# Product turns placed in groups of four in the plan of a graph convolution with layer norm

### What does this kernel compute?

```python
Ws = 0.5 * (W + jnp.swapaxes(W, -1, -2))      # W is adj, 8 x 2048 x 2048
A = jax.nn.sigmoid(U @ U.T)
K = Ws * A[None, :, :]
deg = jnp.maximum(K.sum(axis=-1), EPS)
d = jax.lax.rsqrt(deg)
K = K * d[:, :, None] * d[:, None, :]
y = w_scale * jnp.einsum('bnm,bmc->bnc', K, x)
out = _layernorm(x + y, axis=-1)
```

### What was edited?

The position of a product turn g in the plan becomes that of the last turn of its group of four (3, 7, 11, ..., 31). Items that stood between the turns of a group now stand ahead of the group. Nothing else is edited.

```diff
+    GROUP = 4
+
+
     BUILD_AT, BUILD_RATE, FULL_RATE = 12.2, 0.75, 0.5
...
         if products:
-            turns += [(g, 1, "product", -1, g) for g in range(NTURNS)]
+            turns += [(g // GROUP * GROUP + GROUP - 1, 1, "product", -1, g) for g in range(NTURNS)]
             turns += [(HALF_DONE + 1.5, 3, "transpose_y", -1, 0)]
```

### What does the profiler show before the change?

How to read it: one execution, slowest core, us unless ns; L and a number is a source line. 1 busy time by engine, 2 the same in 40 slices (tenths; PEclk the granted TensorE clock), 3 DMA queues, 4 the chain that set the end, 5 groups by cost and what they waited for, 6 DMA issues and landing times.

```text
span 580.0 us, 11620 instructions
## 1 busy us (share of the span) xinstructions
PE 543.9 (94%) x3261; PEld 296.8 (51%) x3264; DVE 429.2 (74%) x1482; ACT 245.6 (42%) x930; POOL 45.5 (8%) x35
## 2 busy tenths in 40 slices
PE   4898999999999999999999999999999999999991
PEld 4566444664456544664356544564446643565430
DVE  3679755987768777886869778697769877697635
ACT  3887322352334434352524434353334524344342
POOL 1000000000120010200111000200102001200120
PEclk9999999999999999999999999999999999999997
DMA  8996689757988589967898689986898689984011
GB/s 251 408 409 174 226 292 287 273 173 275 314 299 275 198 291 305 324 202 253 304 288 290 210 272 316 322 267 195 298 293 296 201 282 313 302 274 124 0 38 36
DMA packets 61893, 147.21 MB, mean 254 GB/s; under 512 B 27312, under 2 KB 27312, under 8 KB 61872
## 3 DMA queue, kind: packets, MB, share of 16 engines
q1 hardware_dynamic: 45296, 135.94, 69.6%
q0 software_dynamic: 2016, 7.34, 4.4%
q10 hardware_dynamic: 14560, 3.67, 2.8%
HBM read 142.74 MB, written 4.19 MB: 253 GB/s over the span
## 4 chain that ended last, share of the span: by engine, by line
PE 83%; DVE 5%; DMA 4%; issue 3%; SPq 3%; ACT 2%; ACTq 1%; DVEq 0%
PE acc L312 41%; PE psT L290 21%; PE psM L303 18%; DMA K<-in_adj_dram 4%; SPq L244 2%; PE psY L321 1%; DVE K L390 1%; ACT psY L616 1%; DVE K L380 1%; ACT K L584 1%; DVE K L478 1%; DVE work L433 1%; DVE K L441 1%; ACTq L645 0%; DVE nwt L403 0%
## 5 line engine op out<-in xcount | busy, mean ns | idle before, releaser
L312 PE MATMUL acc<-K,work 128*64 128x512 f32 x1024 | 266.5, 613 | 9.1 <-DVE work L433 9.1
L380 DVE TENSOR_TENSOR K<-psT,K 128x512 f32<-128x512 f32 (+1 forms) x320 | 193.5, 607 | 108.3 <-PE psT L290 106.8
L584 ACT ACTIVATE K<-psM 128x512 f32<-128x512 f32 (+3 forms) x288 | 151.4, 527 | 263.5 <-PE psM L303 262.9
L390 DVE SCALAR_TENSOR_TENSOR K<-K,A 128x512 f32<-128x512 f32 (+1 forms) x320 | 197.3, 618 | 0.1
L290 PE MATMUL psT<-ident,K 128*128 128x128 f32 x1088 | 176.1, 280 | 3.1 <-DMA K<-in_adj_dram 1.5
L290 PEld LDWEIGHTS psT<-ident,K 128*128 128x128 f32 x1088 | 122.4, 141 | 109.7 <-DVE K L380 66.1
L303 PE MATMUL psM<-ident,K 128*128 128x128 f32 x960 | 154.7, 278 | 2.2 <-ACT K L584 1.5
L303 PEld LDWEIGHTS psM<-ident,K 128*128 128x128 f32 x960 | 109.2, 140 | 67.6 <-ACT K L584 38.1
L312 PEld LDWEIGHTS acc<-K,work 128*64 128x64 f32 x1024 | 54.6, 135 | 70.3 <-issue 56.7
L584 ACT ACTIVATION_READ_ACCUMULATOR K<-psM 128x1 f32 x288 | 56.7, 197 | 0.0
L680 POOL TENSOR_TENSOR work<-work,nmean 128x1024 f32<-128x1024 f32 x7 | 13.3, 1899 | 291.3 <-DVE nmean L452 291.3
(11 more groups left out here) (70 smaller groups left out, 161.6 us busy)
## 6 DMA issues: line engine op xcount, KB each, us to landing
K<-in_adj_dram SPq DMA_DIRECT2D x256, 512.0 KB, 5.9
work<-in_x_dram POOLq DMA_DIRECT2D x7, 512.0 KB, 8.4
work<-in_x_dram ACTq DMA_DIRECT2D x14, 256.0 KB, 5.7
out_dram<-work POOLq DMA_DIRECT2D x7, 512.0 KB, 8.9
work<-in_x_dram SPq DMA_DIRECT2D x2, 256.0 KB, 10.2
K<-in_x_dram SPq DMA_DIRECT2D x1, 512.0 KB, 4.0
out_dram<-K SPq DMA_DIRECT2D x2, 256.0 KB, 2.6
A<-in_L_gnn_U_dram SPq DMA_DIRECT2D x1, 128.0 KB, 3.0
```

The lines of the kernel that those rows point to most:

```text
L312: last = nc.tensor.matmul(acc[h * C:(h + 1) * C, m * SQ:(m + 1) * SQ], xs[:, I * S + r, :], K[:, I, m, r, h, :], start=(I == 0 and r == 0) ...
L380: nc.vector.tensor_tensor(row, psT[:, g % 2, c0:SQ], row, ALU.add).then_inc(sum_done, 1)
L390: nc.vector.scalar_tensor_tensor(row, row, 1.0, A[:, A_AT[s, r]:A_AT[s, r] + SQ - c0], ALU.mult, ALU.mult, accum_out=part[:, I * S + r, J: ...
L584: nc.scalar.activation(square(J, I, c, 0, n), psM[:, g % 2, 0:n], ACT.Copy, accum_out=part[:, J * S + c, at:at + 1]).then_inc(k_low, 1)
```

### How long did it take before?

| | |
|---|---|
| time, median of 3 | 580.57 us (580.24 to 582.94) |
| profiled execution, span | 580.0 us |
| TensorE busy | 543.9 us (94%) |
| VectorE busy | 429.2 us (74%) |
| ScalarE busy | 245.6 us (42%) |
| granted TensorE clock, mean | 0.993 |
| TensorE's share of the chain that ended last | 83% |
| products, L312 | 266.5 us busy, 1024 instructions |
| build transposes, L290 | 176.1 us busy, 1088 instructions |
| mirror transposes, L303 | 154.7 us busy, 960 instructions |
| DMA, mean over the span | 254 GB/s |

### Did it help?

Slower: a run takes 8.4% more time than it did.

The kernel with groups of four takes 631.48 us (median of 4, 628.64 to 638.40) against 581.62 us for the kernel before in the same session: the ratio is 1.0837, 95% interval 1.0788 to 1.0886. About 50 us more, with seven passes that have both products and builds: about 7 us a pass. The profiled execution is the slowest of the four (638.40 us, span 636.6 us), so its rows are read for where the waits stand and not for the total.

A forecast was written before the change was run, and what follows sets the result against it. Bound by TensorE, held to two rows ahead of VectorE at 1.21 us a row. About 68.5 us a pass against 66.9, plus 0.2 for loads, gave +1.8 us seven times, about 12 us: 592 us, range 568 to 608.

The forecast's parts named there:

- The direction: Whole kernel: slower with groups of four, chance 0.63, by +1.8 us a pass, about 12 us over seven passes.
- the reason that VectorE gives: During a 3.58 us group VectorE, with two rows in hand, runs dry about 1.5 us; then TensorE waits row by row.
- The prediction's sum: One pass: builds between groups, 3.58 us for each group and some 4 us for its end, about 68.5 against 66.9 us.
- the prediction's formula: Between two groups, k builds take about 2.0 + 1.21 (k - 3) us, or TensorE's own work where that is more.
- the term for the loads: At the build needing turn 19, one group and two rows behind it, burst loads add an estimated 0.2 us a pass.
- The gain: TensorE's runs of products fall from about 28 to 8 a pass; at about 0.3 us per switch, about 6 us less work.
- The way to the other side: VectorE's residual and scale steps fill the groups' time, half of 6 us stays gained, about 560 us; faster had chance 0.25.

### Why was the prediction wrong: right in its direction, a quarter of the size?

The main cause of the 50 us is twofold, and shown. VectorE's pace costs about 35 us: a group of four products outlasts the two rows that VectorE has in hand. When VectorE multiplied only 128 columns of each row by A, so that a row took about 0.81 us and not 1.21, the grouped kernel took 34 to 35 us less. Late loads cost about 27 us: a build that needs the pieces freed by turns 16 to 19 now arrives before their loads. When each load after the first batch brought only half of its piece, the grouped kernel took 27 to 28 us less. Against these two stands the gain from fewer switches between products and transposes: with both edits together the grouped kernel takes 569.06 us, against 579.27 us with the same edits and the turns single, as before, so about 10 us are left of it.

- **The direction, and the reason that VectorE gives, held.** The prediction said that TensorE can be only two rows ahead, that VectorE runs dry during a group of 3.58 us and that TensorE then waits row by row. The trace shows VectorE dry for 2.11 us at one group (about 1.5 was forecast) and TensorE's next transposes at VectorE's step of 1.21 us. Waits for VectorE, those of the products for the scaled x with them, rose from 9.9 to 28.5 us.
- **The pass without late loads was sized nearly right.** The prediction's sum gave about 68.5 us for a pass. With loads that bring half of each piece, and in a pass whose clock stayed at 1.00, it measured 69.03 us against 66.90 before. Its parts were less right than their sum: six builds between two groups took 6.45 and 6.76 us where the prediction's formula gives 5.63, and four builds 2.28 us where it gives 3.21. The mean over the seven passes is higher: with these loads the groups cost 23.7 us, or 3.4 us a pass where 1.6 were forecast. The mean granted clock of that profiled run was 0.971, against 0.991 for single turns with the same loads, so some passes also lose to the clock.
- **The step that failed is the term for the loads.** The prediction named the right build, the one that needs turn 19, and then set "an estimate of 0.2 us" a pass for it. In one pass TensorE waited 3.02 us there and 0.75 us at the late build that needs turn 31, which now precedes the first group of the next pass. The halved loads took back 27.2 us, or 3.9 us a pass. Less the seven times 0.2 us that were counted, that is about 26 of the 38 us between the 12 that were forecast and the 50 that were measured; the other 12 are the 3.4 us a pass in place of 1.6. The rows before held what was needed: the build began 6.0 us after turn 19, and a load took a median of 5.9 us, so there was almost no slack. The change worked on both sides of it. Turn 24 moved behind the build, so TensorE was there in 4.8 us; and the four loads were issued within 1.7 us, so that the last landed 7.44 us after its issue.
- **The clock was not in the sum at all.** In one pass of the kernel with groups of four, TensorE's granted clock was 0.55 in the first 2.3 us of the group of turns 16 to 19 and 0.50 in the 3.1 us after the load wait: the lower level, 1.2 GHz, against 2.4 GHz nearly everywhere else in the pass. Ahead of the first fall TensorE had waited for VectorE and ScalarE in short pieces (1.24, 0.55 and 0.45 us), ahead of the second 3.02 us for the load. The group took 4.67 us and not 3.58, and the 16 transposes after the load wait 3.54 us, where 0.66 and three times 0.44 us make 1.98. By these rows an estimate of 2.6 us for the lower level stands in the 8.4 us by which this pass is longer than one before. The Trainium skill, "TensorE: Matmul & The Clock Gate", Part 1, states that the gate sets the array's clock by how busy it has been; the trace agrees, in that both falls follow idle pieces. Short waits alone do not decide a fall: with half loads the same three waits left the clock at 1.00 in one pass, where the group took 3.58 us, and came ahead of a fall in another, where it took about 4.8. No run here removes the low clock alone, so its share within the 27 and the 35 us stays open.
- **The gain was put too high.** About 6 us a pass were to be saved by 20 fewer switches. With half loads and the clock at 1.00 TensorE's busy time in a pass fell from 65.44 to 63.22 us, by 2.2 us. Every row for which TensorE waits begins again with four transposes of 0.66 us and not 0.44, so part of the switches came back as restarts. The forecast time felt little of it, as the sum counts most of the gaps between groups by VectorE's rows.
- **The way to the other side was real, at another size of group.** The prediction saw about 560 us if VectorE filled the groups' time with other work. Groups of two, of 1.87 us each and so shorter than two rows of VectorE (2.42 us), took 570.62 us, 1.9% faster than the kernel before, with 7.9 us of waits for VectorE and 5.8 us for loads.

### What carries over to other kernels?

Batching like work on the busiest engine pays here while a batch is shorter than what the neighbour has buffered: two rows of VectorE make 2.42 us, two products of together 1.87 us brought 11 us, and four of 3.58 us cost 50. Only these two sizes were run, and late loads had a part in both times. When the order of consumers changes, compare for every load the time from the release of its buffer to its next reader with the time that the load takes, and count a burst as one long transfer: where the slack before was about 0.1 us, arriving 1.2 us earlier with a load that landed 1.8 us later became a wait of 3.0 us. An engine that is 94% busy still has to be asked how far it may run ahead.

### What did the runs show of the hardware?

- TensorE's clock fell to its lower level after waits of only about half to one and a quarter us that came one after another, just ahead of a group of products. They do not decide it: with loads that bring half of each piece the same waits (1.24, 0.55 and 0.45 us) left it at 1.00 in one pass. Five waits of 0.16 to 0.35 us of its weight loads, in another stretch of that pass of the kernel with groups of four, left it at 1.00 too. Groups of two, whose longest wait for VectorE was 0.4 us, kept 1.00 throughout the two passes that were read.
- The clock came back, and stayed up, while TensorE ran nothing but transposes. After a load wait, with no product from 404.36 to 411.7 us, it was 0.50 until 407.5 us and 0.99 from there on. In the kernel before, from 43.0 to 56.9 us, with transposes alone, it was 1.00.
- Four transposes of 128 x 128 take 0.66 us when TensorE starts them after a wait and 0.44 us behind other transposes, so a wait costs about 0.2 us more than its length.
- With the loads issued in fours the median from issue to landing rose from 5.9 to 7.0 us, though the mean traffic fell from 254 to 231 GB/s.
